# A four-layer graph kernel on one core: a rebuilt opening of the counting sort, and 224 of its transfers issued in later phases

## The edit

1. `start`, `write_list` (twice), `find_disorder`, the clearing source and `store_lists` become one phase, `begin`. It loads the edge columns first, then `x`, and makes the `src` records in place of a round trip through DRAM.
2. All other weights are loaded in `count_keys` by SP, between the first two slots' low-digit loads and the rest of them.
3. `count_keys` builds only the high-digit map by spreading (98 values in place of 128). The low-digit map is compared across partitions, turned by PE and copied back by ACT.
4. The clearing transfers are issued by ACT at the head of `send_in_order`.
5. The last 8 slots (224 columns) of `send_in_order` are not sent there. Their records and rows are kept, and POOL sends them in the read-back, the vector phases and the projections of layers 0 and 1 (20+12+8+100+30+44+10). The `src` list is read back after layer 1.

```diff
-def start(c, g, a):            # constants; all weights loaded, and waited for
+def constants(c):
...
+def begin(c, g, a, by_dst, by_src, flag, recs, own, far, zero, none1):
...
+                for s in by_sp[0:edge_loads]:
+                    dve.wait_ge(s.sem, 16)
+                cut_digits(nc, st, own, part[:], cols[:, 0, :])
+                dve.sem_inc(c.dve_gave.sem, 1)
+                cut_digits(nc, st, far, part[:], cols[:, 1, :])
...
+                for n, (dst, src) in enumerate(loads):
...
+                    sp.dma_start(dst, src, allow_slow_non_contiguous=True).then_inc(s.sem, 16)
...
 def count_keys(...):
             def _(sp):
-                for dst, src in clears:
+                def load(i, s):
+                    sp.dma_start(low[s][:], everywhere(c.lows_d, 2 * K * i + s * K, P)).then_inc(c.loaded[s].sem, 16)
+
+                load(0, 0)
+                load(0, 1)
+                for dst, src in jobs:                      # the weights
                     sp.dma_start(dst, src).then_inc(c.stored[0].sem, 16)
...
+                with sp.Fori(0, EIT - 1) as i:
+                    for s in range(2):
+                        sp.wait_ge(c.pe_gave.sem, c.pe_gave.at(4 * i + (2 * s + 2)))
+                        load(i + 1, s)
...
+            def _(act):
...
+                            act.wait_ge(c.pe_gave.sem, c.pe_gave.at(4 * i + (2 * s + h + 1)))
+                            act.wait_ge(c.copied[h].sem, c.copied[h].at(2 * i + s))
+                            nc.scalar.activation(low_map[h][:], turn[h][:, 0:HK, :], ACT.Copy).then_inc(c.act_gave.sem, 1)
...
             def _(dve):
-                        for half in range(2):
-                            nc.vector.tensor_tensor(
-                                maps[s][:, half, :, :],
-                                spread(own[:, half, bass.ds(2 * K * i + s * K, K)][:, :, None], [P, K, P]),
-                                spread(c.iota_row[:][:, None, :], [P, K, P]), ALU.is_equal)\
-                                .then_inc(c.mapped[s].sem, 1)
+                        dve.wait_ge(c.loaded[s].sem, c.loaded[s].at(16 * i + 16))
+                        nc.vector.tensor_scalar(low[s][:], low[s][:], c.lane[:], None, ALU.is_equal)\
+                            .then_inc(c.maps_made.sem, 1)
+                        dve.wait_ge(c.copied[1].sem, c.copied[1].at(2 * i + (s - 1)))
+                        nc.vector.tensor_tensor(
+                            high_map[s][:], spread(own[:, 0, bass.ds(2 * K * i + s * K, K)][:, :, None], [P, K, NC]),
+                            spread(c.iota_row[:, 0:NC][:, None, :], [P, K, NC]), ALU.is_equal).then_inc(c.mapped[s].sem, 1)
...
+                # PE, a slot: 28 transposes of low[s] into turn[h], 28 matmuls (28 matmuls before)
...
 def send_in_order(...):
+    ON = EIT - LATE // 2                                   # LATE = 8
...
             def _(act):
+                for dst, src in clears:
+                    act.dma_start(dst, src).then_inc(c.stored[0].sem, 16)
...
+                    if late_at is None:
+                        dve.wait_ge(c.gathered[s].sem, c.gathered[s].at(16 * K * i))
+                        nc.vector.tensor_copy(rank_i[s][:], rank[:]).then_inc(c.computed[s].sem, 1)
+                    else:
+                        nc.vector.tensor_scalar(c.late_rank[:, bass.ds(late_at + s * K, K)], rank[:], 0.0, None, ALU.add)\
+                            .then_inc(c.computed[s].sem, 1)
...
             def _(pool):
-                with pool.Fori(0, EIT) as i:
+                with pool.Fori(0, ON) as i:
...
+def send_late(c, pool, n):
+    for k in range(c.sent_late, c.sent_late + n):
+        pool.indirect_dma_start(out=c.late_to, out_offset=at_rows(c.late_rank[:, k:k + 1]),
+                                in_=c.late_send[:, k, :], in_offset=None).then_inc(c.moved_by_pool.sem, 16)
...
-        read_order(c, by_dst, dst_side)
-        read_order(c, by_src, src_side)
+        read_order(c, by_dst, dst_side, late=20)
         chebyshev_layer(c, by_dst)
         attention_layer(c, by_dst)
+        read_order(c, by_src, src_side, sent=True)
```

More of the change, by code:

```diff
@@ L47 @@
 LOGB = 7
+LATE = 8
 class Signal:
@@ L209, in start @@
     c.eps = c.sb("eps", [P, 1])
[L211 to L233, removed]
-        ]
[L235 to L315, removed]
@@ new lines, in weight_loads, with row @@
+def weight_loads(c, a, w1, att):
+    def row(v):
+        return spread(v.rearrange("(a n) -> a n", a=1), [P, v.shape[0]])
+    loads = [
+        (c.bias0[:], row(a["L0_gnn_b"])),
+        (w1[:], a["L1_gnn_W"]),
+        (c.bias1[:], row(a["L1_gnn_bias"])),
+        (c.w3[0:D, :, :], a["L3_gnn_weight"].rearrange("r i o -> i r o")),
+        (c.w3[D:P, :, :], a["L3_gnn_weight"].rearrange("r i o -> i r o")),
+        (c.w3loop[:], a["L3_gnn_loop_weight"]),
+        (c.bias3[:], row(a["L3_gnn_h_bias"])),
+    ]
+    for h in range(HEADS):
+        loads.append((c.w1h[h // 2][D * (h % 2):D * (h % 2) + D, :], a["L1_gnn_W"][:, h * D:(h + 1) * D]))
+    for k, name in enumerate(("L1_gnn_att_src", "L1_gnn_att_dst")):
+        flat = a[name].rearrange("(a h) d -> a (h d)", a=1)
+        loads.append((att[:, k, :], spread(flat, [D, HEADS * D])))
+    for l in range(N_LAYERS):
+        loads += [
+            (c.wf[l][:, 0:D], a["L2_gnn_nb_W"][l]),
+            (c.wf[l][:, D:P], a["L2_gnn_self_W"][l]),
+            (c.bf[l][0:D, :], a["L2_gnn_nb_b"][l].rearrange("(n a) -> n a", a=1)),
+            (c.bf[l][D:P, :], a["L2_gnn_self_b"][l].rearrange("(n a) -> n a", a=1)),
+            (c.wuv[l][0:D, 0:D], a["L2_gnn_att1_W"][l, 0:D, :]),
+            (c.wuv[l][D:P, D:P], a["L2_gnn_att1_W"][l, D:P, :]),
+            (c.buv[l][:], row(a["L2_gnn_att1_b"][l])),
+            (c.w2[l][:], row(a["L2_gnn_att2_W"][l].rearrange("n a -> (n a)"))),
+            (c.b2[l][:], row(a["L2_gnn_att2_b"][l])),
+        ]
+    return loads
@@ L340, in records @@
     return edge_list[1:EP + 1, :].rearrange("(p j) r -> p j r", j=EC)
[L343 to L374, removed]
-                    sp.dma_start(cols[full:full + 1, f, 0:rest],
-                                 e[full * EC:N_EDGES].rearrange("(p j) -> p j", p=1)).then_inc(c.moved.sem, 16)
-                sp.wait_ge(c.dve_step.sem, c.dve_step.at(2 * len(columns) + 1))
-                sp.dma_start(records(order.list), recs[:]).then_inc(c.moved.sem, 16)
-                for edge_list in (order.list, order.spare):
-                    sp.dma_start(edge_list[0:1, :], ends[0:1, :]).then_inc(c.moved.sem, 16)
-                    sp.dma_start(edge_list[EP + 1:EP + 2, :], ends[1:2, :]).then_inc(c.moved.sem, 16)
-                c.moved.counted(16 * (4 * len(columns) + 5))
-                sp.wait_ge(c.moved.sem, c.moved.at(16 * (4 * len(columns) + 5)))
-        c.end_phase()
 def split_bytes(nc, st, parts, whole_i, tmp_i, n):
@@ L706, in counting_sort, with count_keys @@
+    c.end_phase()
+    g.end_phase()
+def counting_sort(c, order, other, a, recs, own, far, clears, w1, att):
+    with ExitStack() as ctx:
+        start = c.sb("start", [P, 3, P], BF16, ctx)
+        count_keys(c, order, own, start, weight_loads(c, a, w1, att), att, w1)
+        send_in_order(c, order, other, recs, own, far, start, clears)
         order.list, order.spare = order.spare, order.list
-def count_keys(c, order, own, start, clears):
+def count_keys(c, order, own, start, jobs, att, w1):
@@ L712, in count_keys @@
     nc = c.nc
+    HK = K // 2
     with ExitStack() as ctx:
-        maps = [c.sb(f"maps{s}", [P, 2, K, P], BF16, ctx) for s in range(2)]
+        low = [c.sb(f"low{s}", [P, K * P], BF16, ctx) for s in range(2)]
+        low_map = [c.sb(f"low_map{h}", [P, HK, P], BF16, ctx) for h in range(2)]
+        high_map = [c.sb(f"high_map{s}", [P, K, NC], BF16, ctx) for s in range(2)]
         nothing = c.sb("nothing", [P, P], BF16, ctx)
@@ L722, in count_keys @@
         lower = c.sb("lower", [P, 1], ctx=ctx)
-        counts = c.ps("counts", [P, P], ctx=ctx)
-        below = c.ps("below", [P, 1], ctx=ctx)
+        counts = c.ps("counts", [P, 512], ctx=ctx)
+        below = c.ps("below", [P, 512], ctx=ctx)
+        turn = [c.ps(f"turn{h}", [P, HK + 2, P], BF16, ctx) for h in range(2)]
         with nc.Block() as block:
@@ L727, in _ @@
             def _(sp):
-                for dst, src in clears:
-                    sp.dma_start(dst, src).then_inc(c.stored[0].sem, 16)
-                c.stored[0].counted(16 * len(clears))
-                sp.wait_ge(c.stored[0].sem, c.stored[0].at(16 * len(clears)))
+                def load(i, s):
[3 more added lines that the diff above has]
+                for dst, src in jobs:
+                    sp.dma_start(dst, src).then_inc(c.stored[0].sem, 16)
+                c.stored[0].counted(16 * len(jobs))
+                with sp.Fori(0, EIT - 1) as i:
+                    for s in range(2):
+                        sp.wait_ge(c.pe_gave.sem, c.pe_gave.at(4 * i + (2 * s + 2)))
```

(142 more changed lines are left out.)

259 lines of the change are left out of this document (174 added, 85 removed).

## What the kernel has to compute

```python
edge_index = jnp.stack([src, dst])
x = _layernorm(x + _L0_gnn_ref(x, src, dst, L0_gnn_W, L0_gnn_b), axis=-1)
x = _layernorm(x + _L1_gnn_ref(x, edge_index, L1_gnn_W, ...), axis=-1)
x = _layernorm(x + _L2_gnn_ref(x, ..., src, dst), axis=-1)   # sums per src: x = segment_sum(vals * x[col], row)
x = _layernorm(x + _L3_gnn_ref(x, ..., src, dst, edge_type_16), axis=-1)
```

## Baseline

| | |
|---|---|
| time, median of 3 runs | 21543.91 us (21543.11 to 21564.9) |
| profiled execution: time / span | 21544.12 us / 21542.3 us |
| busy: DVE / POOL / PE / ACT | 63% / 60% / 25% / 22% |
| first map of `count_keys` starts | 178.71 us |
| DVE busy in it, 200 to 600 us | 100.00 of every 100 us |
| granted PE clock there, share of full | 0.57 to 0.59 |
| first row of `send_in_order` (stage entered) | 613.08 us |
| its first and last indirect transfer start | 657.2 and 2659.5 us |
| DVE busy, 657 to 2661 us | 1676.59 us |
| first read-back phase | 2671.3 to 2689.5 us |
| low-digit load of a slot (896 KB): issue to landing | 4.5 us, median |

### Profiler output for the unedited kernel

One profiled execution on the slowest core, in us unless ns is written; L12 is line 12 of the kernel. 1 busy time (PEld: TensorE's weight loads), 2 busy tenths in 40 slices (PEclk: granted clock), 3 DMA queues, 4 the chain that ended last, 5 costly groups with the idle time before them and its releaser, 6 DMA issues. The chain is left out here.

```text
span 21542.3 us, 197155 instructions
## 1 busy us (share of the span) xinstructions
PE 5321.5 (25%) x48714; PEld 4627.1 (21%) x48910; DVE 13673.9 (63%) x35861; ACT 4845.1 (22%) x6432; POOL 13014.6 (60%) x13769
## 2 busy tenths in 40 slices
PE   2566500000000300006222263222452222630002
PEld 2444300000000300004222263222452222620001
DVE  7888733323332288886788884888866888933332
ACT  0344300000000288872000072000350000720000
POOL 0577777777777376652777705777327776037774
PEclk7888855555555555556555586555775555865555
DMA  3111122212221044441566683333663333932221
GB/s 135 43 46 47 42 56 52 52 46 53 53 52 46 24 151 151 145 143 51 169 186 188 185 311 103 103 103 104 206 217 94 103 104 104 327 137 52 51 52 37
DMA packets 1347154, 2327.82 MB, mean 108 GB/s; under 512 B 964979, under 2 KB 978560, under 8 KB 1334410
## 3 DMA queue, kind: packets, MB, share of 16 engines
q1 hardware_dynamic: 876650, 1339.12, 18.6%
q0 software_dynamic: 438176, 568.82, 12.0%
q10 hardware_dynamic: 32256, 419.08, 4.8%
HBM read 1341.14 MB, written 984.90 MB: 108 GB/s over the span
## 5 line engine op out<-in xcount | busy, mean ns | idle before, releaser
L1170 POOL DMA_INDIRECT rows<-table,index x4704 | 4440.9, 944 | 1790.3 <-issue 1500.1
L2261 POOL DMA_INDIRECT rows<-table,index x4704 | 4499.3, 956 | 1556.2 <-issue 1526.7
L1192 DVE TENSOR_TENSOR_SCAN rows<-keep,carry,rows 128x28 f32<-128x28 f32 x10752 | 1930.5, 257 | 4015.2 <-DMA rows<-table,index 4015.2
L2312 PE MATMUL row_sums<-masked,own_low 128*128 128x98 f32 x9408 | 1508.5, 340 | 4607.3 <-DVE masked L2363 4607.3
L2312 PEld LDWEIGHTS row_sums<-masked,own_low 128*128 128x128 f32 x9408 | 1485.6, 254 | 4630.5 <-issue 4630.5
L1006 POOL DMA_INDIRECT src_spare<-send,rank_i x1568 | 1507.5, 961 | 1091.8 <-DVE rank_i L920 606.1
L2335 DVE TENSOR_TENSOR_SCAN own<-keep,carry,fill 128x28 f32<-128x28 f32 x10752 | 1930.4, 264 | 13.5 <-DMA fill<-fill 13.5
L1273 PE MATMUL extra<-carry,spills 128*128 128x64 f32 x1176 | 270.6, 423 | 6589.6 <-DVE spills L1256 6589.6
L1663 POOL DMA_INDIRECT rows<-table,index x1568 | 1484.1, 947 | 533.0 <-issue 488.8
L1247 POOL DMA_INDIRECT rows<-scanned,index x588 | 557.9, 949 | 2059.0 <-ACT index L1235 1881.6
L1273 PEld LDWEIGHTS extra<-carry,spills 128*128 128x128 f32 x1176 | 257.2, 330 | 6603.4 <-issue 6603.4
(11 more groups left out here) (378 smaller groups left out, 17582.3 us busy)
## 6 DMA issues: line engine op xcount, KB each, us to landing
scanned<-sums ACTq DMA_DIRECT2D x56, 4620.0 KB
rows<-table,index POOLq DMA_INDIRECT x10976
scanned<-rows SPq DMA_DIRECT2D x168, 896.0 KB
fill<-fill SPq DMA_DIRECT2D x168, 896.0 KB, 7.8
xrows<-rows SPq DMA_DIRECT2D x168, 896.0 KB
rows<-xrows SPq DMA_DIRECT2D x168, 896.0 KB, 4.7
low<-low_maps SPq DMA_DIRECT2D x168, 896.0 KB
scanned<-y ACTq DMA_DIRECT2D x168, 896.0 KB
```

Of the source, the lines that this page charges most:

```text
L1170: pool.indirect_dma_start(out=rows[s][:, k, :], out_offset=None, in_=table, in_offset=at_rows(index[s][:, k:k + 1])).then_inc(c.gathered[s ...
L1192: st.mark(nc.vector.tensor_tensor_scan(rows[s][:, :, f], keep[s][:], rows[s][:, :, f], carry[:, f:f + 1], ALU.mult, ALU.add))
L2261: pool.indirect_dma_start(out=rows[s][:, k, :], out_offset=None, in_=c.table2, in_offset=at_rows(index[s][:, k:k + 1])).then_inc(c.gathere ...
L2312: last = nc.tensor.matmul(row_sums[:, 0:NC], own_low[:, k, :], masked[:, k, :], start=False, stop=False, skip_group_check=True)
```

## Expected

Bounds taken: small phases in the opening, DVE's maps in the count, POOL in the sending. Terms -129 - 49 + 65 - 85 + 7 = -191 us gave 21353 us, 8 in 10 between 21270 and 21435.

## On the chip

New time over old: 0.9891, so faster.

The changed kernel takes 21315.92 us (median of 4, 21308.41 to 21317.9) against 21546.75 us for the kernel before on the same chip: 231 us less, ratio 0.9891 with a 95% interval of 0.9877 to 0.9906. The prediction was 21353 us, 21270 to 21435. The profiled execution took 21308.41 us, its span 21306.6 us; busy are DVE 63%, POOL 61%, PE 25%, ACT 24%.

The account below looks back on a forecast made before the run.

Parts of the forecast that it names:

- The forecast of -191 us: Whole kernel: -129 opening, -49 count, +65 sending's head, -85 its tail, +7 later phases, giving 21353 us.
- its term: Count stage: 435 us before, less 336 us for the new slots and 50 us lost, saves 49 us.
- The count's pace, forecast at 6.0 us a slot: Count: a slot takes 6.0 us in place of 7.76 us, 336 us in all; range 5.2 to 7.2 us.
- a ring slower than DVE: Count: low load, PE's doubled work and ACT's copies form a ring, 6.0 us a slot against DVE's 5 us.
- 36 us for two loads alone: Count: SP's issue of the weights ran from about 10 to 73 us before, two loads alone taking 36 us.
- the 50 us lost to the weights: Count: SP issues the weights ahead of the third slot's load; DVE has two slots of work meanwhile, 50 us lost.
- The opening was forecast 129 us shorter: Opening: one phase replaces six and the weights leave it; it ends at 50 us, 129 us earlier.
- The clears at the head, forecast at 65 us: Sending's head: ACT must issue the clearing transfers before it stages or sums, 65 us lost; they may cost 20 to 80.
- The tail, forecast at 85 us: Sending's end: without POOL's last 8 slots about 80 us saved, and 5 us of landing.
- Later phases hide the late transfers, except 20: Phases after sending: late transfers are hidden there, except 20 in the first read-back, 7 us lost.

## Looking back

### Why the prediction was right in the total and wrong in its terms

The kernel became 231 us faster mainly because DVE's map building in the count went from 7.76 to 4.16 us a slot: the stage fell from 435 to 277 us, and with the old count alone put back the kernel took 21463 us in place of 21316 us. The shorter opening gave another 100 us by the two traces; no run puts the old opening back. Sending 224 transfers late gave 90 us and took back 46 us; with them all sent in their own phase the kernel took 21352 us. The clearing transfers, which had been free beside the old count, cost 70 us in the sending. The forecast of -191 us came near partly by luck: the count did 109 us better than its term, and the opening and the later phases 29 us and 41 us worse than theirs.

**The count's pace, forecast at 6.0 us a slot, was too slow: 4.3 us measured** (SP issued the loads of 54 slots within 228.04 us, 53 steps). This is the step that failed most, 95 us of the sum (336 us against 56 x 4.3 = 241 us); the next point is another 26 us, and some 12 us at the two ends of the stage were not in the sum. Two things were off in it. The comparison of 3584 bf16 values was scaled from a row of 512 values that took 389 ns, to about 2 us (at that row's pace it would be 2.7 us); it takes 1.15 us. And load, comparison, turn and copy were taken to form a ring slower than DVE. They overlap: DVE was busy 218.60 of 235 us, 93%, and PE did its 56 operations a slot at a granted clock of 0.98 in place of 0.6, 221 ns each in place of 310 ns, so the cost of the doubled PE work could not be taken from the old rows. The Trainium skill, "VectorE: DVE Perf Modes", section "The perf-mode tier table", gives `tensor_scalar` on bf16 in SBUF 4x and `tensor_tensor` 2x at most. The trace agrees for the comparison, 3584 values in 1151 ns, 3.1 a ns; the map with both inputs spread ran at 2744 in 3009 ns, 0.9 a ns, less than a third of the comparison's rate. That is within the table, which says what an operation reaches at most, but the half that it allows was not reached here.

**"36 us for two loads alone" was a wrong reading, and with it the 50 us lost to the weights.** All weights together took SP 31 us to issue now, and DVE waited 23.8 us. The two loads take 1.38 us to issue. Before the change they stood behind the `x` load of 31 partitions, while the DMA share was 0.06 (30 to 40 us of that trace). The wait showed at whichever instruction stood next in the queue: weight loads before, an 8 KB store after.

**The opening was forecast 129 us shorter and came 100 us shorter, mostly for the same reason.** That `x` load now held the stores of the digit lists for 28.85 us. With it cut into 16 and 15 partitions the opening ended 22 us earlier and the kernel took 21289 us; the other 7 us are not explained. The Trainium skill, "DMA: Bandwidth & Descriptors", section "Why a DMA increments its semaphore by 16 and not by 1", says that a transfer is split over the largest number of engines up to 16 that divides its outer dimensions, which leaves one for 31. The trace agrees, with its share of 0.06.

**The clears at the head, forecast at 65 us, cost 70 us: right in size, and right on where it shows.** The clears are the transfers of zeros that fill two DRAM buffers. The prediction had ACT's queue, held while it issues them, as the cost. The trace agrees: ACT was held for 81.18 us and the first send started 70 us later. What the prediction missed is that the price follows the transfers. With the same transfers on SP's queue DVE waited 82.1 us for a load behind them and the kernel took 21326 us. With one clear in each turn of two slots no queue was held, the first send came 71 us earlier, and the kernel took 21321 us. Doubling the traffic in that last kernel added 68 us to the phase, 3.8 us for each 3.2 MB. The phase has a loop: POOL sends a slot, the records land, ACT stages the slot after the next behind that landing, and POOL follows. With one clear a turn ACT's mean wait for a landing went from 6.2 to 11.2 us. That the records stand behind the zeros on the DMA engines is how we read this; the runs show the waits and not the order. The old count needed no transfer and ran at 3881 ns a map beside the clears as without them.

**The tail, forecast at 85 us, gave 84: right.** With none, four and eight slots late the phase took 2134, 2064 and 2044 us. That is 5 us for a further slot, the 36 us of POOL less the 31 us that its rows take (eight rows from 2183.7 to 2398.3 us). The other 50 us would then come with the first late slot, though no run has a single one. They fit DVE's first instruction behind this phase in the kernel before:

```profile
2671.38 0.06 DVE L1079 MEMSET dst_keep<- 128x1 f32 x1 [50.02 <-PEq L836]
```

DVE had its last rows 50.02 us before the phase ended, while POOL sent them and waited for their landing. With the last rows kept for later, nobody waits for POOL there (0.56 us in the changed kernel).

**"Later phases hide the late transfers, except 20" failed: 48 us in place of 7.** The step took 1.28 us a transfer and the old length of each phase. But a transfer of POOL that starts while DVE combines two tensors of 6272 values a partition is held until DVE is done. POOL in the layer norm of the changed kernel, a timeline:

```profile
6917.07 0.96 POOL L1120 DMA_INDIRECT src_spare<-late_send,late_rank  x1 [0.30 <-issue]
6918.33 6.32 POOL L1120 DMA_INDIRECT src_spare<-late_send,late_rank  x1 [0.31 <-issue]
6924.96 6.42 POOL L1120 DMA_INDIRECT src_spare<-late_send,late_rank  x1 [0.30 <-issue]
6931.68 0.95 POOL L1120 DMA_INDIRECT src_spare<-late_send,late_rank  x1 [0.30 <-issue]
...
6939.25 6.88 POOL L1120 DMA_INDIRECT src_spare<-late_send,late_rank  x1 [0.30 <-issue]
```

and DVE in it:

```profile
6910.16 6.69 DVE L1590 TENSOR_REDUCE norm<-x_now 128x98 f32<-128x6272 f32 x1 [0.60 <-PEq L1451]
...
6917.13 6.69 DVE L1592 TENSOR_TENSOR x_now<-x_now,norm 128x6272 f32<-128x6272 f32 x1
6923.85 6.69 DVE L1593 TENSOR_TENSOR x<-x_now 128x6272 f32<-128x6272 f32 x1
6930.58 6.68 DVE L1594 TENSOR_REDUCE norm<-x 128x98 f32<-128x6272 f32 x1
...
6938.61 6.69 DVE L1597 TENSOR_TENSOR x_now<-x_now,norm 128x6272 f32<-128x6272 f32 x1
```

Each transfer that starts inside a TENSOR_TENSOR ends 0.8 us behind it; those inside a TENSOR_REDUCE take 0.96 us. The 30 transfers made this phase 22 us longer, 8 made the vector phase ahead of the first projection 10 us longer, 12 made the first vector phase 5 us longer, and 20 made the read-back 14 us longer (25 us of POOL in a phase of 18 us, and some holds). The 100 in the first projection cost nothing. With four slots late and sent in the projections alone, layer 0 had its old length and the kernel took 21250 us; of the 66 us gained, 27 us came in layer 2 and are not explained. The Trainium skill, "SBUF — State Buffer", section "Who interferes with whom", has a DVE instruction with two SBUF inputs contend with a GpSimd instruction that reads SBUF. The trace agrees, if an indirect transfer, whose rows are read from SBUF, counts as one. The same section also reports a `tensor_tensor` that was not seen to stall a DMA; for these transfers the 6.3 to 6.9 us decide.

### What to carry to other kernels

Ask which loop in the receiving phase waits for a landing before moving bulk traffic there; 55 MB that cost nothing beside DVE work cost 70 us in a phase that sends small records and waits for their landing. Work moved into the shadow of another phase is free only where it fits and the engines don't hold each other up, and most of the gain may lie in the first piece moved. When an issue takes long in a queue, look at what stands ahead of it: a DMA share of one sixteenth points at a transfer that a single engine carries.

### What the hardware showed that was not expected

- A load of 31 partitions and 759.5 KB ran at 22 to 33 GB/s with a DMA share of 0.06; as 16 and 15 partitions the share was 0.33 to 0.94.
- POOL's indirect transfer took 6.3 to 6.9 us in place of 0.96 us when it began inside a DVE TENSOR_TENSOR of 6.69 us with two SBUF inputs.
- The granted PE clock in the count was 0.57 to 0.59 before, with PE busy 41%, and 0.98 after, with PE busy 80%.
- Writes of 3.2 MB, 7.5 us each at the 430 GB/s that the clears reached in the kernel before, cost 3.8 us each in a phase whose DMA share was 0.15 without them (1000 to 1800 us).
- Layer 2's first step took 2979 us in the kernel with four late slots and 3003 to 3011 us in the nine others, with the same code. No run here explains it.
